# A Mamba layer's y-transposes and projection queued behind the next tile's first products, and its segment sums with the triangle as the stationary operand

## The chip, the cores and the metric

One core of one Trainium2 chip runs the whole program, eight layers in one launch. The metric is the device time in microseconds (us), the median of the runs. TensorE (PE) multiplies, VectorE (DVE), ScalarE (ACT) and GpSimd (POOL) do the rest; each works through its own queue in order and waits there on semaphores.

## The reference

Eight layers act on x, 1024 tokens of 256 features (4 sequences of 256): RWKV, mixture of experts, Mamba, mixture of experts, attention, mixture of experts, attention, mixture of experts, each on a layer norm of x and added to x. Only the third is touched:

```python
proj = x @ in_proj_w.T                      # gate 512, hBC 640, dt 8
hBC = silu(causal_conv4(hBC)); h, Bm, Cm = split(hBC)      # 8 heads of 64; state 64
dt = softplus(dt + dt_bias); A_d = -exp(A_log) * dt
L[i, j] = exp(sum(A_d[i+1 .. j]))           # segment sums, lower triangle
Y = (C B^T * L) @ (h * dt)  +  C @ state * exp(cumsum(A_d))  +  D * h
yf = Y * silu(gate)
x  = x + (norm_w * yf * rsqrt(mean(yf^2) + eps)) @ out_proj_w.T
```

## The kernel before

Mamba's tokens are worked in 8 tiles of 128 (`TILES`; two tiles, `h` 0 and 1, to each of 4 sequences `b`). First come the input projections and the convolution of everything; then a loop over the tiles, to which the change belongs. It is written out once for each engine, and the engines meet through semaphores. A tile t passes through:

- TensorE `head_work(t)`: four transposes of h into bank 0 (key htok, L563); C times B into bank 2 (gm, L567); in an even tile the transpose of B into bank 7 (btok, L572) and a suffix sum into bank 6 (L574), in an odd one a prefix sum into bank 6 (L577); then the segment sums of 8 heads, four heads in each of banks 3 and 4 (seg, L583). For a head, GpSimd's `decays` (L1667) has made `m1` = triangle times the head's 128 values, and TensorE multiplies it with the other triangle.
- ScalarE `head_work(t)`: copies htok, btok, takes the exponentials (L979 to L998).
- VectorE `mixing(t)`: masks gm (L1363, which frees bank 2), then 8 products `mt` (L1375) that wait for the exponentials.
- TensorE `outputs(t)`: a state product or the product with the state (L593 or L597, bank 6), then 16 matmuls into bank 5 (ydiag, L601).
- VectorE: y = ydiag + D h (L1387, "y(t)" below), in an odd tile two more operations (L1392, L1395), then times the gate into `yf` (L1397).
- TensorE `turn_y(t)`: four transposes of yf into bank 1 (L609). VectorE `turned(t)`: times the norm weights into yfT (L1348). TensorE `project(t)`: 8 matmuls into bank 7 (L616). VectorE `residual(t)`: adds into X (L1354) and counts up x_ready.
- ScalarE squares yf for the norm (L1015), GpSimd makes the D h term `dh` (L1678), `hdec` (L1684), and `rms(t)` (L1696, L1697).

Into this loop the start of the next layer is woven. After tiles 2, 4 and 6 VectorE norms a finished pair of tiles (`ln`: statistics L1155 to L1160, then L1165 after GpSimd's power L1632). After tiles 3, 5 and 7 TensorE transposes such a pair (`turn_pair`, `ln_T`, L435) into banks 0 and 1, and ScalarE copies them out (`xT_copy`, L878) right after the square of that tile.

A bank is taken by `claim(pe, bank, key, freed_by)`: it makes TensorE's queue wait until the bank's *last* user in TensorE's order has been read. The order of the queue so decides what is waited for. In the loop of before, TensorE's iteration t is head_work(t+1), outputs(t), project(t-1), turn_y(t), turn_pair in 3, 5 and 7. VectorE's is y(t) to yf(t), mixing(t+1), turned(t), residual(t-1), ln in 2, 4 and 6. GpSimd's is dh(t), hdec(t) if t is even, decays(t+2), rms(t-1), and the power of ln in 2, 4 and 6; its dh(t) waits for y(t-1). ScalarE's is head_work(t+1), the state's copy if t is even, the square of tile t, and the two copies in 3, 5 and 7.

Of the kernel before, what the change touches and what calls it, by code (L numbers as in the profile page):

```python
# [26 lines left out]
P = 128  # L27
B, T, D = 4, 256, 256
TILES = B * T // P
# [3 lines left out]
MH, MP, MN = 8, 64, 64  # L33
# [22 lines left out]
def build(nc, a, out):  # L56
    with ExitStack() as ctx:
# [26 lines left out]
        ident, tri_gt, tri_le, tri_lt, ones = (mats[:, i, :] for i in range(5))  # L84
# [195 lines left out]
        def claim(pe, b, key, freed_by):  # L280
            if free_at[b] is not None:
                pe.wait_ge(*free_at[b])
            free_at[b] = freed_by
            used[b] += 1
            fills[key] = b, used[b]
            return bank[b]
# [58 lines left out]
        def eager_next(layer):  # L345
            return layer in (RWKV, MOE0, MAMBA) and layer + 1 < LAYERS
# [79 lines left out]
        def _(pe):  # L426
# [50 lines left out]
            def turn_pair(layer, b):  # L477
                for t in pair(b):
                    ln_T(layer, t)
# [49 lines left out]
            def mamba():  # L529
                layer = MAMBA  # L530
                pe.wait_ge(w_in["mamba"], 32)
                for t in range(EARLY_SEQ * HALVES):
                    dt_proj(layer, t)
                turn_pair(layer, B - 1)
                for t in pair(B - 1):
                    dt_proj(layer, t)
                for b in range(B):
                    xb_ = xT[:, :, b, 1:T + 1]
                    for i in range(3):
                        bk = 2 + 3 * (b % 2) + i  # L540
                        p = claim(pe, bk, ("conv", b, i), (ms["tap"], 3 * CHUNKS * b + 2 * CHUNKS + 2 * i + 2))
                        for j in range(2):
                            lo = ME + (2 * i + j) * P if i < 2 else 2 * ME + j * MN
                            m = P if i < 2 else MN
                            for c in range(DC):
                                ins = mm(p[0:m, j * T:(j + 1) * T], mb_in[:, c, lo:lo + m], xb_[:, c, :],  # L546
                                         start=(c == 0), stop=(c == DC - 1))
                        ins.then_inc(full[bk], 1)
                    for h in range(HALVES):
                        t = b * HALVES + h  # L550
                        p = claim(pe, TPB[h], ("gate", t), (ms["sg"], t + 1))
                        for c in range(DC):
                            ins = mm(p[:, :], xcols(t)[:, c, :], mb_in[:, c, 0:ME], start=(c == 0), stop=(c == DC - 1))
                        ins.then_inc(full[TPB[h]], 1)

                def head_work(t):
                    b, h = t // HALVES, t % HALVES
                    lo = h * P

                    pe.wait_ge(ms["cvs"], 2 * (b + 1))  # L560
                    p = claim(pe, TPB[0], ("htok", t), (ms["htok"], t + 1))
                    for c in range(MC):
                        ins = nc.tensor.transpose(p[:, c * P:(c + 1) * P], hs[:, c, b, lo:lo + P], ident)  # L563
                    ins.then_inc(full[TPB[0]], 1)

                    p = claim(pe, 2, ("gm", t), (ms["gm"], t + 1))
                    ins = mm(p[:, 0:P], bc[:, 0, b, lo:lo + P], bc[:, 1, b, lo:lo + P], start=True, stop=True)  # L567
                    ins.then_inc(full[2], 1)
                    pe.wait_ge(ms["ad"], 1)
                    if h == 0:  # L570
                        p = claim(pe, 7, ("btok", b), (ms["btok"], b + 1))
                        nc.tensor.transpose(p[:, 0:MN], bc[:, 0, b, lo:lo + P], ident[0:MN, 0:MN]).then_inc(full[7], 1)  # L572
                        p = claim(pe, 6, ("suf", b), (ms["esuf"], b + 1))
                        mm(p[:, 0:MH], tri_gt, a_d[:, t * MH:(t + 1) * MH], start=True, stop=True).then_inc(full[6], 1)  # L574
                    else:
                        p = claim(pe, 6, ("pre", b), (ms["epre"], b + 1))
                        mm(p[:, 0:MH], tri_le, a_d[:, t * MH:(t + 1) * MH], start=True, stop=True).then_inc(full[6], 1)  # L577

                    pe.wait_ge(ms["m1"], MH * (t + 1))
                    for q in range(2):  # L580
                        p = claim(pe, 3 + q, ("seg", t, q), (ms["L"], 2 * t + q + 1))
                        for i in range(4):
                            ins = mm(p[:, i * P:(i + 1) * P], m1[:, t % 2, 4 * q + i, :], tri_le, start=True, stop=True)  # L583
                        ins.then_inc(full[3 + q], 1)

                def outputs(t):
                    b, h = t // HALVES, t % HALVES
                    lo = h * P
                    if h == 0:
                        pe.wait_ge(ms["hdec"], b + 1)  # L590
                        pe.wait_ge(ms["btok"], b + 1)
                        p = claim(pe, 6, ("state", b), (ms["st"], b + 1))
                        mm(p[0:MN, :], btok, hdec, start=True, stop=True).then_inc(full[6], 1)  # L593
                    else:
                        pe.wait_ge(ms["st"], b + 1)
                        p = claim(pe, 6, ("yoff", b), (ms["y1"], b + 1))
                        mm(p[:, :], bc[:, 1, b, lo:lo + P], mst, start=True, stop=True).then_inc(full[6], 1)  # L597
                    p = claim(pe, 5, ("ydiag", t), (ms["y"], t + 1))
                    for i in range(MH):
                        pe.wait_ge(ms["mt"], MH * t + i + 1)  # L600
                        ins = mm(p[:, i * MP:(i + 1) * MP], mt[:, i, :], htok[:, t % 2, i * MP:(i + 1) * MP],  # L601
                                 start=True, stop=True)
                    ins.then_inc(full[5], 1)

                def turn_y(t):
                    pe.wait_ge(ms["yf"], t + 1)
                    p = claim(pe, TPB[1], ("yfT", t), (ms["yfT"], t + 1))
                    for c in range(MC):
                        ins = nc.tensor.transpose(p[:, c * P:(c + 1) * P], yf[:, c * P:(c + 1) * P], ident)  # L609
                    ins.then_inc(full[TPB[1]], 1)  # L610

                def project(t):
                    pe.wait_ge(ms["yfT"], t + 1)
                    p = claim(pe, 7, ("mbo", t), (x_ready, layer * TILES + t + 1))
                    for c in range(MC):
                        ins = mm(p[:, 0:D], yfT[:, c, :], mb_out[:, c, :], start=(c == 0), stop=(c == MC - 1))  # L616
                    ins.then_inc(full[7], 1)

                head_work(0)
                for t in range(TILES):  # L620
                    if t + 1 < TILES:
                        head_work(t + 1)
                    outputs(t)
                    if t >= 1:
                        project(t - 1)
                    turn_y(t)
                    if t in (3, 5, 7) and eager_next(layer):
                        turn_pair(layer + 1, (t - 3) // 2)
                project(TILES - 1)

            def dt_proj(layer, t):
# [510 lines left out]
        def _(dve):  # L1142
# [161 lines left out]
            def mamba():  # L1304
# [39 lines left out]
                def turned(t):  # L1344
                    dve.wait_ge(*filled(("yfT", t)))
                    if t >= 1:
                        dve.wait_ge(*filled(("mbo", t - 1)))
                    V.tensor_tensor(yfT, filled_bank(("yfT", t))[:, :].rearrange("p (c n) -> p c n", c=MC),  # L1348
                                    mb_norm[:, :].unsqueeze(2).to_broadcast([P, MC, P]), ALU.mult).then_inc(ms["yfT"], 1)
# [29 lines left out]
                for t in range(TILES):  # L1379
# [17 lines left out]
                    V.tensor_tensor(yf, yf, sg[:, t, :], ALU.mult).then_inc(ms["yf"], 1)  # L1397
                    if t + 1 < TILES:
                        mixing(t + 1)
                    turned(t)  # L1400
                    if t >= 1:
                        residual(t - 1)
                    if t in (2, 4, 6) and eager_next(layer):
                        ln(layer + 1, pair((t - 2) // 2))
                residual(TILES - 1)
# [206 lines left out]
        def _(pool):  # L1612
# [45 lines left out]
            def mamba():  # L1658
# [3 lines left out]
                def decays(t):  # L1662

                    if t >= 2:
                        pool.wait_ge(*filled(("seg", t - 2, 1)))
                    for i in range(MH):
                        G.tensor_scalar(m1[:, t % 2, i, :], tri_gt, a_d[:, t * MH + i:t * MH + i + 1], 1.0,  # L1667
                                        ALU.mult, ALU.mult).then_inc(ms["m1"], 1)

                wide = "p (h n) -> p h n"  # L1670
# [274 lines left out]
```

## Time and profile before

| what | value |
|---|---|
| median of 3 runs | 995.65 us (991.24 to 996.65) |
| the profiled execution, its own time | 990.07 us |
| its span | 988.2 us |
| mean granted TensorE clock | 0.849 of 2.4 GHz |
| TensorE matmuls busy | 760.6 us (77%) |
| VectorE busy | 601.7 us (61%) |
| ScalarE busy | 361.2 us (37%) |
| GpSimd busy | 344.8 us (35%) |

The span is the time between the first and the last instruction on the profiled core; some 2 us lie around it. Busy times of engines overlap. The Mamba tile loop runs from about 205 us to 309 us of the span; the rest belongs to layers that the change leaves alone.

### The profile page before, as it was taken

How to read it: one execution, taken by the hardware profiler on the slowest of the kernel's cores; microseconds unless marked ns; L12 is line 12 of the kernel's file. 1: busy time of each engine (PE TensorE's matmuls, PEld its weight loads, DVE VectorE, ACT ScalarE, POOL GpSimd, SP SyncE). 2: the span in 40 equal slices, each digit the busy share in tenths (PEclk: the TensorE clock that was granted, in tenths of full speed). 3: DMA queues.
4: the chain of work that ended last, by engine and by line, in shares of the span. 5: the costliest groups of instructions: out<-in, count | busy, mean ns of one | idle time of the engine just before them, and what ended most of it. 6: DMA issues, size and time to landing. Idle time of an engine off the chain costs nothing.

```text
span 988.2 us, 18675 instructions
## 1 busy us (share of the span) xinstructions
PE 760.6 (77%) x5662; PEld 572.5 (58%) x5662; DVE 601.7 (61%) x1731; ACT 361.2 (37%) x1090; POOL 344.8 (35%) x484
## 2 busy tenths in 40 slices
PE   3567999988787999789883899916879873999900
PEld 2454446667565444687772788804768761888700
DVE  6995565866554565677868344434887858344432
ACT  2211002652211000667741455503667740555400
POOL 4411001044321010333004666467523004666374
PEclk9796998999887998889985899957779975999955
DMA  8000000000004702633010455536433000565443
GB/s 320 11 1 1 1 1 0 1 1 1 1 1 193 190 0 44 83 62 62 2 44 1 144 181 182 160 99 132 85 58 62 19 28 6 159 184 182 156 112 100
DMA packets 60074, 75.79 MB, mean 77 GB/s; under 512 B 8528, under 2 KB 52568, under 8 KB 59364
## 3 DMA queue, kind: packets, MB, share of 16 engines
q1 hardware_dynamic: 50768, 49.46, 18.8%
q0 software_dynamic: 9216, 25.18, 9.0%
q8 instruction: 51, 0.84, 0.4%
q14 instruction: 39, 0.32, 0.1%
HBM read 50.75 MB, written 23.86 MB: 75 GB/s over the span
## 4 chain that ended last, share of the span: by engine, by line
PE 57%; DVE 22%; issue 7%; ACT 5%; POOL 4%; DMA 4%; SPq 1%; DVEq 0%; POOLq 0%; ACTq 0%
PE bank L498 11%; PE bank L838 9%; PE bank L851 6%; PE bank L821 3%; POOL early L1747 3%; PE bank L546 2%; PE bank L684 2%; PE bank L712 2%; PE bank L583 2%; PE bank L730 2%; PE bank L673 2%; ACT late L1069 2%; DMA early<-grouped_y,slot 2%; DVE early L1534 2%; PE bank L435 2%
## 5 line engine op out<-in xcount | busy, mean ns | idle before, releaser
L1734 POOL DMA_INDIRECT late<-normed_x,tok x128 | 121.2, 947 | 63.2 <-PE bank L821 54.0
L1632 POOL TENSOR_TENSOR rstd<-ve,neghalf 128x2 f32<-128x2 f32 (+1 forms) x27 | 20.6, 762 | 327.5 <-DVE ve L1160 327.5
L498 PE MATMUL bank<-early,xT 128*128 128x512 f32 x256 | 120.0, 624 | 0.0
L838 PE MATMUL bank<-arena,late 128*128 x512 | 109.3, 337 | 0.0
L878 ACT ACTIVATE xT<-bank 128x256 f32<-128x256 f32 x64 | 24.4, 389 | 210.3 <-PE bank L435 209.9
L1564 DVE TENSOR_TENSOR late<-late,bank 128x96 f32<-128x96 f32 x128 | 32.6, 254 | 107.9 <-ACT late L1119 106.6
L1431 DVE TENSOR_TENSOR late<-bank,late 128x384 f16<-128x384 f32 x128 | 71.2, 556 | 25.8 <-ACT late L1069 25.6
L498 PEld LDWEIGHTS bank<-early,xT 128*128 128x128 f32 x256 | 49.8, 200 | 61.0 <-issue 53.0
L838 PEld LDWEIGHTS bank<-arena,late 128*128 128x128 f32 x512 | 81.8, 193 | 4.9 <-issue 2.5
L1113 ACT ACTIVATE late<-bank 128x256 f32<-128x256 f32 x128 | 49.0, 383 | 93.4 <-PE bank L821 93.4
L712 PE MATMUL bank<-mats,late 128*128 128x128 f32 x384 | 71.6, 300 | 12.3 <-ACT late L1061 11.7
L730 PE MATMUL bank<-vt,late 128*128 128x17 bf16 x1920 | 68.5, 172 | 14.6 <-DVE late L1446 14.0
L730 PEld LDWEIGHTS bank<-vt,late 128*128 128x128 f16 x1920 | 68.3, 98 | 18.5 <-issue 15.4
L851 PE MATMUL bank<-arena,late 96*128 x256 | 76.7, 382 | 0.0
L1747 POOL DMA_INDIRECT early<-grouped_y,slot x64 | 61.1, 955 | 42.2 <-DMA grouped_y<-late 23.7
L435 PE MATMUL bank<-mats,xn 128*128 128x128 f32 x128 | 31.8, 359 | 56.2 <-DVE xn L1165 41.0
L1069 ACT ACTIVATE late<-bank 128x384 f16<-128x384 f32 x128 | 63.6, 497 | 24.7 <-PE bank L712 24.5
L1061 ACT ACTIVATE late<-bank,nmax 128x256 f32<-128x256 f32 x128 | 61.0, 477 | 0.0
L1597 DVE SCALAR_TENSOR_TENSOR X<-early,wts,X 128x256 f32<-128x256 f32 x64 | 32.0, 500 | 46.4 <-DMA early<-grouped_y,slot 45.1
L1290 DVE SCALAR_TENSOR_TENSOR acc<-bank,cmb,acc 128x256 f32<-128x256 f32 x96 | 41.6, 478 | 30.0 <-PE bank L498 29.8
L821 PE MATMUL bank<-mats,late 128*128 128x128 f32 x256 | 50.8, 280 | 8.4 <-DMA late<-normed_x,tok 7.9
L712 PEld LDWEIGHTS bank<-mats,late 128*128 128x128 f32 x384 | 43.9, 153 | 21.3 <-ACT late L1061 18.7
(239 smaller groups left out, 1659.2 us busy)
## 6 DMA issues: line engine op xcount, KB each, us to landing
grouped_y<-late SPq DMA_DIRECT2D x128, 128.0 KB, 1.8
arena<-in_gu_w SPq DMA_DIRECT2D x1, 6144.0 KB, 19.1
early<-q_parts SPq DMA_DIRECT2D x48, 128.0 KB, 4.9
arena<-in_dn_w SPq DMA_DIRECT2D x1, 3072.0 KB, 32.7
q_parts<-late SPq DMA_DIRECT2D x16, 192.0 KB, 2.1
early<-in_f_w SPq DMA_DIRECT2D x1, 2048.0 KB
normed_x<-xn SPq DMA_DIRECT2D x16, 128.0 KB, 1.8
late<-normed_x,tok POOLq DMA_INDIRECT x128, 2.9
```

The lines of the kernel that those rows point to most:

```text
L435: ins = nc.tensor.transpose(p[:, c * P:(c + 1) * P], xn[:, t, c * P:(c + 1) * P], ident)
L498: ins = mm(p[:, :], xcols(t)[:, c, :], f0_w[:, c, pair * 512:(pair + 1) * 512], start=(c == 0), stop=(c == DC - 1))
L712: ins = nc.tensor.transpose(p[:, c * P:(c + 1) * P], pexp[:, n % 3, c * P:(c + 1) * P], ident)
L730: ins = mm(bank[bk][:, lo:lo + VW], w[:, n % 3, c * P:(c + 1) * P], vt[:, seq % 3, l, h * NG + g, :], start=(k == 0), stop=(k == len(todo) ...
L821: ins = nc.tensor.transpose(bank[k][:, i * P:(i + 1) * P], xb[:, c % 4, i * P:(i + 1) * P], ident)
L838: ins = mm(bank[2 + k][:, 0:2 * FI], xbT[:, k, i, :], gu_w[:, i, bass.ds(e, 2 * FI)], start=(i == 0), stop=(i == DC - 1))
L851: mm(bank[6 + k][:, 0:D], hT[:, k, :], dn_w[:, bass.ds(e, D)], start=True, stop=True).then_inc(s["down"], 1)
L1061: nc.scalar.activation(pexp[:, n % 3, P:3 * P], p[:, P:3 * P], ACT.Exp, bias=nmax[:, n % 4, 1:2]).then_inc(as_["exp"], 1)
L1069: nc.scalar.activation(p_hi[:, n % 3, :], filled_bank(("turn", n))[:, 0:3 * P], ACT.Copy).then_inc(as_["hi"], 1)
L1431: V.tensor_tensor(p_lo[:, n % 3, :], filled_bank(("turn", n))[:, 0:3 * P], p_hi[:, n % 3, :], ALU.subtract).then_inc(as_["lo"], 1)
L1734: G.indirect_dma_start(out=xb[:, j % NXB, :], out_offset=None, in_=xn_d[:], in_offset=bass.IndirectOffsetOnAxis(ap=tok[:, j:j + 1], axis=0 ...
L1747: G.indirect_dma_start(out=yg[:, i % NYG, :], out_offset=None, in_=yg_d[:], in_offset=bass.IndirectOffsetOnAxis(ap=slot[:, i:i + 1], axis= ...
```

## The change

TensorE's iteration t becomes head_work(t+1), turn_y(t-1), outputs(t), project(t-1), turn_pair. VectorE does residual(t-1) before turned(t). For the segment sums, the triangle tri_gt is now the stationary operand and m1, made with the other triangle, is the moving one, so that four heads go through in one matmul of 512 columns; before, each head's m1 was stationary, and tri_le moved, 128 columns at a time. The wait for m1 is split in two.

```diff
-                    pe.wait_ge(ms["m1"], MH * (t + 1))
                     for q in range(2):
+                        pe.wait_ge(ms["m1"], MH * t + 4 * q + 4)
                         p = claim(pe, 3 + q, ("seg", t, q), (ms["L"], 2 * t + q + 1))
-                        for i in range(4):
-                            ins = mm(p[:, i * P:(i + 1) * P], m1[:, t % 2, 4 * q + i, :], tri_le, start=True, stop=True)
-                        ins.then_inc(full[3 + q], 1)
+                        mm(p[:, :], tri_gt, m1[:, t % 2, 4 * q:4 * q + 4, :], start=True, stop=True).then_inc(full[3 + q], 1)
...
                 for t in range(TILES):
                     if t + 1 < TILES:
                         head_work(t + 1)
+                    if t >= 1:
+                        turn_y(t - 1)
                     outputs(t)
                     if t >= 1:
                         project(t - 1)
-                    turn_y(t)
                     if t in (3, 5, 7) and eager_next(layer):
                         turn_pair(layer + 1, (t - 3) // 2)
+                turn_y(TILES - 1)
                 project(TILES - 1)
...
                     if t + 1 < TILES:
                         mixing(t + 1)
-                    turned(t)
                     if t >= 1:
                         residual(t - 1)
+                    turned(t)
                     if t in (2, 4, 6) and eager_next(layer):
                         ln(layer + 1, pair((t - 2) // 2))
...
                     for i in range(MH):
-                        G.tensor_scalar(m1[:, t % 2, i, :], tri_gt, a_d[:, t * MH + i:t * MH + i + 1], 1.0,
+                        G.tensor_scalar(m1[:, t % 2, i, :], tri_le, a_d[:, t * MH + i:t * MH + i + 1], 1.0,
                                         ALU.mult, ALU.mult).then_inc(ms["m1"], 1)
```

## Rows read from the trace of the kernel before

**Rows 1.** Busy time in the tile loop's stretch: length, engines (x instructions), granted clock, DMA.

```profile
204.00:309.00 105.00, 81.70 (x452) 66.15 (x453) 61.20 (x144) 29.94 (x67) 38.81 (x79) 0.87 0.00 1
```

**Rows 2.** Waits in that stretch: waiter <- releaser: us in total, times, longest.

```profile
PE bank L609 <- DVE late L1397: 10.5, 5, 4.3
...
PE bank L572 <- DVE X L1354: 3.9, 2, 2.0
```

**Rows 3.** The chain in order of time (start, us, what): y(t) of the eight tiles.

```profile
215.76 0.70 DVE late L1387
...
224.02 0.70 DVE late L1387
...
233.91 0.70 DVE late L1387
...
245.96 0.70 DVE late L1387
...
263.26 0.70 DVE late L1387
...
273.71 0.70 DVE late L1387
...
290.63 0.70 DVE late L1387
...
298.93 0.69 DVE late L1387
```

**Rows 4.** The timeline after y(3) (start, us, engine, line, operation [idle before <-releaser]).

```profile
245.76 1.95 PE L616 MATMUL bank<-early,late 128*128 128x256 f32 x8
...
248.42 0.69 DVE L1397 TENSOR_TENSOR late<-late,arena 128x512 f32<-128x512 f32 x1
249.03 0.28 DVE L1363 TENSOR_TENSOR arena<-bank,mats 128x128 f32<-128x128 f32 x1
...
249.68 0.19 ACT L1015 ACTIVATION_READ_ACCUMULATOR late<-late 128x1 f32 x1
250.08 0.39 ACT L878 ACTIVATE xT<-bank 128x256 f32<-128x256 f32 x1 [0.21 <-PE bank L435]
...
253.75 0.66 PE L435 MATMUL bank<-mats,xn 128*128 128x128 f32 x2 [3.71 <-DVE late L1348]
```

**Rows 5.** The timeline after y(4).

```profile
264.60 0.28 DVE L1363 TENSOR_TENSOR arena<-bank,mats 128x128 f32<-128x128 f32 x1
...
267.62 0.48 DVE L1354 SCALAR_TENSOR_TENSOR X<-bank,mrs,X 128x256 f32<-128x256 f32 x1
268.02 0.74 DVE L1155 BATCH_NORM_STATS2 st<-X 128x6 f32<-128x256 f32 x2
...
268.25 0.24 PE L572 MATMUL bank<-mats,arena 64*128 64x64 f32 x1 [1.95 <-DVE X L1354]
...
270.20 1.50 DVE L1165 TENSOR_SCALAR xn<-X,mv,rstd 128x256 f32<-128x256 f32 x2 [0.88 <-POOL rstd L1632]
```

**Rows 6.** The chain in order of time: pieces on TensorE.

```profile
181.02 3.63 PE bank L553 x8
...
212.79 1.00 PE bank L593 x2
...
217.89 0.44 PE bank L563 x4
...
219.12 1.89 PE bank L583 x16
...
254.41 0.85 PE bank L563 x4
...
256.51 3.61 PE bank L583 x16
```

**Rows 7.** Single microseconds, columns as in Rows 1; the first figure after the engines is the granted clock.

```profile
257.00:258.00 1.00, 1.00 (x7) 1.00 (x6) 0.00 (x0) 0.00 (x0) 0.00 (x0) 0.50 0.00 0
...
267.00:268.00 1.00, 0.00 (x0) 0.00 (x0) 1.00 (x3) 0.00 (x0) 0.00 (x0) 1.00 0.00 0
```

## The prediction, made before the changed kernel was run

> **What bounds the kernel now.** I first read the busy times in the tile loop's stretch: TensorE is busy 81.7 of 105 us [rows 1], VectorE 61.2. TensorE comes nearest to filling the loop, and leaves 23 us. The waits say on whom it waits: its y-transposes wait 10.5 us for yf, and the transpose of B waits 3.9 us for a residual [rows 2]; after y(3) the norm transposes wait 3.71 us for `turned` [rows 4]. The chain in order of time shows the loop as a hand-over between two engines: VectorE's y(t) starts when TensorE's ydiag(t) ends, and TensorE works towards ydiag(t+1) from what VectorE then frees. So I take the loop apart by the starts of y [rows 3]. The seven periods are 8.26, 9.89, 12.05, 17.30, 10.45, 16.92 and 8.30 us. The two long ones are those with a turn_pair, after y(3) and y(5). All below is counted in us from the y(t) that opens a period.
>
> **TensorE's pieces.** From the first h-transpose to the next y takes 224.02 - 217.89 = 6.13 at the full granted clock, and 263.26 - 254.41 = 8.85 at half [rows 3, 6]; 257 to 258 us shows 0.50 there [rows 7], the lower of the clock's two levels (1.2 of 2.4 GHz). The difference, 2.7, is what one such fall costs. It followed TensorE's wait of 3.71 in one case. A wait of 1.95 in 266 to 268 us left the clock at 1.00 [rows 5, 7], one of the same kind before tile 4 did not.
>
> **The segment sums.** 16 instructions of 128 columns took 1.89, or 118 ns each [rows 6]. Now there are 4 of 512 columns, the same 2048 columns in all. Eight 512-column matmuls took 3.63, 454 ns each, so 1.82 for four; the two in L593 took 1.00, so at most 2.00 [rows 6]. At half clock 3.61 becomes perhaps 3.5. I take 0.07 saved a tile, nearly nothing, bounded by +0.2 and -0.1 a tile. GpSimd's m1 costs the same with either triangle, and it is made long before, so the split wait gains nothing. The Trainium skill, "TensorE: Matmul & The Clock Gate", on what overlaps in packing, says that a weight load overlaps a running matmul only if the row group differs, and its LDWEIGHTS section puts 128 columns at about 107 ns. By it twelve loads fewer a tile would give 1.3 us, an estimate from that page; the row, with 118 ns from one matmul to the next, leaves no room for such a load.
>
> **The move of turn_y.** TensorE no longer waits for yf (ready at 1.4 in an even period, 3.15 in an odd one) before head_work(t+2). The transposes still cost their 0.44, only later. What is next to be late? Each claim in head_work must be read again.
> - Bank 2: gm(t+2) needs VectorE's masking of gm(t+1), which comes right after yf(t). It ends at 249.31 - 245.96 = 3.35 in an odd period [rows 3, 4] and at 264.88 - 263.26 = 1.62 in an even one [rows 3, 5]. So the wait for yf comes back at once, 0.2 later, and only the h-transposes (0.44) are moved ahead of it.
> - Bank 0, after tiles 3 and 5: the h-transposes must wait until ScalarE has copied the first norm transpose, and ScalarE does that only after squaring yf: 3.91 for the square [rows 4], plus 0.39, so 4.35. In the changed order GpSimd is making m1 when the odd tile's add runs, which can cost a further 0.3 to 0.4; I take 4.7.
> - Bank 7, even t with t of 2 or more: the transpose of B needs residual(t-1). It was at 4.36 [rows 3, 5], behind `turned` (0.60 start to start); now the residual goes first, so at 3.75, and the transpose 0.63 later, at 4.4 instead of 5.0.
>
> **Period by period, after.**
> - After y(0): gm at 1.65, then 6.13 - 0.44 = 5.69, turn_y 0.44: 7.8, against 8.26. Saves 0.4.
> - After y(1): gm at 3.4, the same two: 9.4 to 9.5, against 9.89. Saves 0.5.
> - After y(3) and y(5): 4.7, then 8.85 (half clock) and 0.45 for turn_y: 14.0, against 17.30 and 16.92. Saves 3.3 and 2.9. At full clock 4.7 + 6.13 + 0.44 = 11.3, which saves 6.0 and 5.6. TensorE is idle from about 1 (project takes until 1.75 from ydiag's end [rows 4], but y starts late here, below) to 4.7, as long as the 3.71 after which the clock was low. I take half clock.
> - After y(2) and y(4) the change costs. VectorE's queue is turned(t), then ln, then y(t+1). Turned(t) now waits for turn_y(t), which stands behind head_work(t+2): 4.4 + 0.56 + 1.85 + 0.44 = 7.25, where it started at 3.75. Queued behind it are the statistics, at 7.25 + 0.6 = 7.85, and from their start to the end of ln is 271.70 - 268.02 = 3.7 [rows 5], so that y(t+1) starts at 11.5 although ydiag(t+1) is done near 10.3. GpSimd's dh(t+1) waits behind the same ln's power, and is ready within those 3.7. If the clock falls in the 1.8 of idle before 4.4, add some 1.4: 12.9. One of the two waits of this kind brought a fall before; I let one do so: 12.9 against 12.05 and 11.5 against 10.45. Loses 0.9 and 1.05.
> - After y(6): no head_work follows; VectorE's own chain with ln (8.30) is as before, 0.
> - After y(7): turn_y(7) now claims bank 1 behind the norm transposes, which ScalarE copies after the square: 0.76 + 2 x 0.39 = 1.55 later than yf, while the 0.66 of transposes [rows 4] no longer stands between `turned` and project(7). Loses 0.9.
> - Segment sums ahead of y(0): 0.1.
>
> Sum: 0.4 + 0.5 - 0.9 + 3.3 - 1.05 + 2.9 + 0 - 0.9 + 0.1 = 4.35 us. No DMA is issued in the moved steps. The later layers start from x_ready and move as a whole, the expert weights' load too. Against the profiled execution's 990.07 that gives 985.7; that execution lies 5.6 under the median, so by the median I subtract the same from 995.65: 991.3.
>
> **The rivals.**
> 1. *The forecast*, half clock after y(3) and y(5): 991.3. Its own range is 989.5 (no fall in the even periods) to 993. For it: 3.71 us of idle gave half clock. 0.52.
> 2. *The clock holds* in one or both turn_pair periods, as it did through the 1.95 us of idle near 267 [rows 5, 7]: 2.7 each, so 988.6 with one and 985.9 with both, 984.5 if the even periods hold too. Against it stands the idle of about 3.7. 0.26.
> 3. *The gains cancel*: the norm chain behind turn_y costs 2.5 in both periods (half clock), and odd periods pay the 0.4 of contention and the slower 2.00 a tile for the sums. 4.35 less 1.4, less 1.4: 1.5 saved, 994. 0.09.
> 4. *Slower: the clock stays at half from y(2) to y(7)*, because each period there has its gap of 1.8 to 3.7. Then also the state product and ydiag (3.0 together at full clock) double: odd periods 14.0 + 3.0 = 17.0, even ones, by TensorE, 4.4 + 2 x 5.46 + 0.9 = 16.2 [rows 3, 5]. The four come to 66.4 against 56.7 before; with the rest some 10 slower, 1005. It decides against the change once more than half of the doubled stretch is at 1.2 GHz. Against it: the clock came back before ydiag in every tile seen. 0.09.
> 5. *The sums cost by instruction, not by column*: four at 118 ns instead of sixteen, 1.42 a tile on a piece that lies on the path in every period: 11 more, 980. The 454 ns of a 512-column matmul speak against it [rows 6]. 0.04. The rule of the Trainium skill on weight loads, cited above, points this way.
>
> **From these the numbers.** Predicted 991.3. Range: down to 983, which takes in rival 2, and up to 997, which takes in rival 3 and the median's own scatter (991.24 to 996.65). Left out are rivals 4 and 5 and a little scatter, under 0.2. About 0.5% (5 us) is what a measurement of this kernel can tell from no change. The forecast lies 0.4% below before, so most of it is "same": of 0.52 I give 0.16 to faster and 0.36 to same; rival 2 is faster (0.23 of 0.26); rival 3 same; rival 4 slower; rival 5 faster. Faster 0.43, same 0.48, slower 0.09.
>
> **What the profile after would show.** TensorE's wait for L1397 gone, in its place gm (L567) waiting for L1363, and after y(3) and y(5) the h-transposes (L563) waiting for ScalarE's L878 until about 4.7. VectorE's `turned` idle for TensorE's y-transposes until 7.25 after y(2) and y(4), and y(3), y(5) following ln directly. Four seg matmuls in 1.8 us. The periods as listed. I would be wrong if the first h-transpose after y(3) came well before 4.3, if y(3) started with ydiag's end, or if the granted clock in those stretches were other than 0.50.

## The result and the profile after

The changed kernel took 986.08 us in the median (979.16 to 989.83, 4 runs) against 995.56 us (991.24 to 996.65, 4 runs): a ratio of 0.9896, 95% interval 0.9863 to 0.9928. It is faster by 1.0%, some 10 us. The forecast was 991.3 us, 0.4% faster, in a range of 983 to 997; the measured time lies in that range, but outside the narrower 989.5 to 993 that the prediction gives to its own mechanism. The profiled execution took 985.55 us, its span is 983.8.

The chain in order of time after the change (start, us, what): y(t) of the eight tiles.

```profile
216.89 0.70 DVE late L1387
...
224.69 0.70 DVE late L1387
...
234.12 0.70 DVE late L1387
...
245.58 0.68 DVE late L1387
...
259.00 0.70 DVE late L1387
...
270.46 0.68 DVE late L1387
...
282.92 0.70 DVE late L1387
...
291.21 0.69 DVE late L1387
```

The last residual, after and then before, from the timeline:

```profile
301.27 0.48 DVE L1354 SCALAR_TENSOR_TENSOR X<-bank,mrs,X 128x256 f32<-128x256 f32 x1 [3.94 <-PE bank L614]
```

```profile
308.08 0.48 DVE L1354 SCALAR_TENSOR_TENSOR X<-bank,mrs,X 128x256 f32<-128x256 f32 x1 [4.01 <-PE bank L616]
```

The differences between the starts of y, beside those of before [rows 3] and the forecast; "end" is from y(7) to the last residual (301.27 - 291.21; before, 308.08 - 298.93).

| us after | y0 | y1 | y2 | y3 | y4 | y5 | y6 | sum | end |
|---|---|---|---|---|---|---|---|---|---|
| before | 8.26 | 9.89 | 12.05 | 17.30 | 10.45 | 16.92 | 8.30 | 83.17 | 9.15 |
| forecast | 7.8 | 9.4 | 12.9 | 14.0 | 11.5 | 14.0 | 8.3 | 77.9 | 10.05 |
| after | 7.80 | 9.43 | 11.46 | 13.42 | 11.46 | 12.46 | 8.29 | 74.32 | 10.06 |

The loop and its end are 8.85 - 0.91 = 7.9 us shorter. Four entries and the end came out within 0.1 us; the three that missed (y2, y3, y5) are those into which I had put a stretch at half clock.

The waits in the loop's stretch after (waiter <- releaser: us, times, longest).

```profile
DVE late L1348 <- PE bank L607: 13.1, 5, 3.0
...
PE bank L563 <- ACT xT L878: 6.5, 2, 3.2
...
PE bank L607 <- ACT xT L878: 3.7, 1, 3.7
...
PE bank L572 <- DVE X L1354: 3.6, 2, 1.8
...
PE bank L567 <- DVE arena L1363: 2.5, 2, 1.3
```

TensorE's wait for yf [rows 2] is gone, and each wait foretold in its place is there: gm for its mask (1.3), the h-transposes for ScalarE's norm copies (3.2), the last turn_y for the same (3.7), and `turned` for the y-transposes that now stand behind head_work (3.0). The timeline after y(2), where the change costs:

```profile
241.37 0.69 DVE L1348 TENSOR_TENSOR late<-bank,mb_norm 128x512 f32<-128x512 f32 x1 [3.00 <-PE bank L607]
241.97 0.74 DVE L1155 BATCH_NORM_STATS2 st<-X 128x6 f32<-128x256 f32 x2
...
244.16 1.50 DVE L1165 TENSOR_SCALAR xn<-X,mv,rstd 128x256 f32<-128x256 f32 x2 [0.88 <-POOL rstd L1632]
...
245.58 0.67 DVE L1387 TENSOR_TENSOR late<-bank,arena 128x512 f32<-128x512 f32 x1
```

`turned` starts 7.25 us after y(2), as worked out, the norm follows it, and y(3) follows the norm with no wait for TensorE shown. After y(3):

```profile
247.01 0.80 DVE L1395 TENSOR_TENSOR late<-late 128x512 f32<-128x512 f32 x1
247.84 0.74 DVE L1397 TENSOR_TENSOR late<-late,arena 128x512 f32<-128x512 f32 x1
...
249.16 0.19 ACT L1015 ACTIVATION_READ_ACCUMULATOR late<-late 128x1 f32 x1
...
249.76 1.09 PE L563 MATMUL bank<-mats,arena 128*128 128x128 f32 x4 [3.23 <-ACT xT L878]
```

The h-transposes start at 4.18; I had taken 4.7. And the granted clock, in single microseconds, two of the idle and then one of the sums (columns as in [rows 1]):

```profile
247.00:248.00 1.00, 0.00 (x0) 0.00 (x0) 0.95 (x2) 0.00 (x0) 1.00 (x2) 1.00 0.00 0
248.00:249.00 1.00, 0.00 (x0) 0.00 (x0) 1.00 (x4) 0.38 (x1) 0.92 (x3) 0.77 0.00 0
...
252.00:253.00 1.00, 1.00 (x3) 0.48 (x3) 1.00 (x4) 0.18 (x1) 1.00 (x3) 0.50 0.00 0
```

### The profile page after: what moved, and what is told of

It is laid out like the page before. It is cut to its first block, busy times and chain, and to the rows that moved or that the text cites. A ratio compares the mean times of both kernels' runs of the same rounds, so it can differ in the third digit from the quotient of the medians.

```text
span 983.8 us, 18491 instructions
## 1 busy us (share of the span) xinstructions
PE 762.0 (77%) x5566; PEld 564.5 (57%) x5566; DVE 601.8 (61%) x1731; ACT 359.7 (37%) x1090; POOL 346.6 (35%) x484
## 4 chain that ended last, share of the span: by engine, by line
PE 56%; DVE 21%; issue 7%; ACT 5%; POOL 5%; DMA 4%; SPq 1%; DVEq 0%; POOLq 0%; ACTq 0%
PE bank L498 11%; PE bank L838 9%; PE bank L851 6%; PE bank L821 3%; POOL early L1747 3%; PE bank L546 2%; DMA early<-grouped_y,slot 2%; PE bank L712 2%; PE bank L684 2%; PE bank L582 2%; ACT late L1069 2%; PE bank L730 2%; DVE early L1534 2%; PE bank L673 2%; PE bank L845 1%
## 5 line engine op out<-in xcount | busy, mean ns | idle before, releaser
L1569 DVE COPY late<-bank 128x256 f32<-128x256 f32 x128 | 54.3, 424 | 2.4 <-PE bank L851 1.1
```

The lines of the kernel that those rows point to most:

```text
L1569: V.tensor_copy(yb[:, c % NXB, :], bank[6 + k][:, 0:D]).then_inc(s["yb"], 1)
```

## The experiments

Twelve runs were made: ten new kernels, and the kernels before and after once more. The ratio is to the kernel before and comes from all executions of a run; the periods come from the one execution of it that was profiled.

| us after | y0 | y1 | y2 | y3 | y4 | y5 | y6 | sum | end | ratio (95%) |
|---|---|---|---|---|---|---|---|---|---|---|
| before_again | 8.26 | 9.89 | 12.06 | 17.37 | 10.45 | 16.96 | 8.29 | 83.28 | 9.15 | 1.0001 (0.9975 to 1.0026) |
| after_again | 7.81 | 9.43 | 11.46 | 12.45 | 11.46 | 12.46 | 8.29 | 73.36 | 10.05 | 0.9903 (0.9867 to 0.9939) |
| seg_only | 11.36 | 9.82 | 10.39 | 17.37 | 10.38 | 16.82 | 8.30 | 84.44 | 9.15 | 1.0022 (0.9996 to 1.0048) |
| order_only | 7.87 | 9.51 | 11.52 | 12.46 | 11.52 | 12.47 | 8.30 | 73.65 | 10.06 | 0.9907 (0.9868 to 0.9945) |
| pair_first | 9.86 | 9.89 | 10.44 | 11.59 | 12.06 | 14.35 | 8.30 | 76.49 | 10.51 | 0.9937 (0.9913 to 0.9962) |
| residual_first | 11.31 | 9.89 | 9.85 | 17.80 | 9.86 | 17.30 | 8.30 | 84.31 | 9.08 | 0.9994 (0.9975 to 1.0014) |
| copies_first | 7.81 | 9.43 | 11.45 | 9.43 | 11.45 | 9.44 | 8.29 | 67.30 | 8.58 | 0.9860 (0.9820 to 0.9899) |
| norm_first | 11.06 | 9.43 | 11.92 | 10.91 | 13.75 | 10.91 | 8.30 | 76.28 | 8.38 | 0.9857 (0.9812 to 0.9901) |
| gm_last | 6.76 | 8.10 | 12.02 | 12.42 | 14.81 | 11.33 | 8.29 | 73.73 | 9.71 | 0.9884 (0.9852 to 0.9917) |
| btok_last | 8.10 | 9.44 | 9.78 | 13.70 | 9.78 | 13.89 | 8.30 | 72.99 | 9.67 | 0.9855 (0.9821 to 0.9889) |
| all_three | 6.77 | 8.10 | 10.78 | 9.07 | 10.79 | 9.07 | 8.30 | 62.88 | 9.28 | 0.9752 (0.9705 to 0.9799) |
| all_four | 6.43 | 8.09 | 8.46 | 9.35 | 8.36 | 9.45 | 8.30 | 58.44 | 8.62 | 0.9703 (0.9673 to 0.9732) |

**Do the periods repeat?** Both kernels once more, unedited.

> The kernel before once more, as a second profile of it. Theory 1 (the periods of the tile loop are set by waits and the clock in it, and repeat): y(0) to y(7) is 83 us within 2, the ratio 1.000 within 0.003, and executions differ by up to 5 us outside the loop. Rival (the loop itself scatters, and the first profile was a lucky or unlucky one): y(0) to y(7) differs by 3 us or more from 83.2.

> The changed kernel once more. Theory 1: y(0) to y(7) is 74.3 us within 2, plus up to 1.5 where an even period's 1.8 us of idle brings half clock; ratio 0.989 to 0.993. Rival (part of the measured ratio of 0.9896 was scatter of few runs): ratio 0.993 to 0.996, as 4.4 us of span in the first profiles say.

They do: 83.28 after 83.17, each period within 0.1. The changed kernel's 73.36 differs from 74.32 in one place: after y(3), 12.45 for 13.42, by where the half clock begins. TensorE waited 3.23 us for ScalarE's copy in both. In after the clock fell in that wait (0.77 from 248 to 249 us), ahead of the h-transposes at 249.76. In after_again the h-transposes started at 248.48, and the clock was at 1.00 until 250, 1.5 us into TensorE's work:

```profile
250.00:251.00 1.00, 1.00 (x2) 0.34 (x1) 1.00 (x2) 0.05 (x1) 1.00 (x3) 0.54 0.00 0
```

Of the ten executions of after_again four took 977.9 to 980.5 us and six 985.5 to 991.6. The two profiles of the changed kernel, of 985.55 and 978.40 us, differ by 7.2 us of span: 1.3 ahead of y(0), 1.0 from y(0) to the last residual, 4.9 behind it. For the other executions no trace shows where the time went.

**The two halves of the change.** seg_only has the sums' edit without the order's, order_only the reverse:

```diff
-                        for i in range(4):
-                            ins = mm(p[:, i * P:(i + 1) * P], m1[:, t % 2, 4 * q + i, :], tri_le, start=True, stop=True)
-                        ins.then_inc(full[3 + q], 1)
+                        mm(p[:, :], tri_gt, m1[:, t % 2, 4 * q:4 * q + 4, :], start=True, stop=True).then_inc(full[3 + q], 1)
```

> The kernel before with the segment sums in the new form alone (triangle stationary, 4 matmuls of 512 columns a tile, the split wait), in the old order. Theory 1 (the whole gain is the order's): 0.07 us a tile, some 0.6 us in all, ratio 0.999 to 1.001; the eight y(t) periods stay within 0.2 us of before (8.2, 9.8, 12.0, 17.2, 10.4, 16.8, 8.3) where the granted clock is the same. Rival (the new sums bring a gain of their own, as the measured gain of some 10 us is more than the 7.9 us by which the tile loop of the profiled run was shorter): ratio 0.997 or less, with the sums shorter than 1.8 us a tile or a higher granted clock.

> The kernel before with the new order alone (turn_y(t-1) behind head_work(t+1), residual before turned), the segment sums in the old form. Theory 1: the same periods as the changed kernel, 7.9, 9.5, 11.5, 13.5, 11.5, 12.5 to 13.5, 8.3 us, y(0) to y(7) about 75 us instead of 83, ratio 0.989 to 0.993. Rival (the sums' form matters): half of the gain at most, ratio 0.995 or more.

Order alone gives a gain that can't be told from the whole, 0.9907 against 0.9896 and 0.9903; the sums alone give nothing that can be told (1.0022). Tile by tile, order_only is 0.06 to 0.08 us longer than the changed kernel after y(0), y(1), y(2) and y(4). That is the price of the old form, 1.89 against the chain's row of after:

```profile
219.42 1.82 PE bank L582 x4
```

In seg_only the 11.36 after y(0) is a half clock there that neither profile of before has; residual_first and norm_first have it too, pair_first in part.

**Where in the order?** pair_first is the kernel before with one line moved, residual_first with VectorE's swap alone:

```diff
-                    turn_y(t)
                     if t in (3, 5, 7) and eager_next(layer):
                         turn_pair(layer + 1, (t - 3) // 2)
+                    turn_y(t)
```

> The kernel before with one edit: turn_pair ahead of turn_y(t), so that the norm transposes no longer claim bank 1 behind yfT. Theory 2 (nearly all that the change won lies after y(3) and y(5), where turn_pair waited for turned, and the rest of the move is worth about 1 us): periods of 11.3 us there at full clock and 13.9 at half, instead of 17.3 and 16.9; all others as before (8.3, 9.9, 12.05, 10.45, 8.3); the end 10.0; y(0) to y(7) 72 to 77 us, ratio to before 0.990 to 0.995. Rival (the gain comes from turn_y standing behind head_work): those two periods stay above 15 us, ratio 0.997 or more.

> The kernel before with VectorE's residual(t-1) ahead of turned(t) alone. Theory: the transpose of B is released 0.6 us sooner after y(2) and y(4) (11.4 and 9.85 us instead of 12.05 and 10.45), while turn_pair waits 0.4 longer for turned after y(3) and y(5): about 0.4 us in all, not to be told from none, ratio 0.998 to 1.001. Rival (that swap carries a good part of the gain): ratio 0.996 or less.

pair_first brings 0.9937, 6 of the 10 us (by the interval, 4 to 9). In its profile the gain lies in the two turn_pair periods: 34.2 us of before become 25.9. Against that stand 1.4 us lost at the end and 1.6 by a half clock after y(0). Its turn_y waits for the same copies as the h-transposes do in the changed kernel:

```profile
250.67 0.63 PE L609 MATMUL bank<-mats,late 128*128 128x128 f32 x4 [2.75 <-ACT xT L878]
```

So most of what the change won is that turn_pair no longer claims bank 1 behind `turned`. That head_work covers turn_y is worth less, but not nothing. The changed kernel's two periods come to the same 25.9 us only because its clock fell in both, and pair_first's in one: after y(3) pair_first took 11.59 us at full clock, where the changed kernel would take about 10.6 (worked out below), 1 us less. It also gains 0.5 after each of y(0) and y(1), where pair_first gains nothing. And at full clock the period after y(2) takes 10.44 here against 11.46 in the changed kernel: the forecast's loss by the norm chain, seen alone. The swap of residual and turned gives 0.6 after y(2) and y(4) at full clock and takes back 0.4 to 0.5 after y(3) and y(5), as expected; beside the new order it is needed: without it the transpose of B would wait for residual(t-1), that for turned(t), and that for turn_y(t), which stands behind the transpose in TensorE's queue. That is read from the code: the new order without the swap was not run.

**The waits that the change left, one at a time.** Four single edits of the changed kernel: ScalarE's copies ahead of its wait for yf; VectorE's ln ahead of turned; gm's product, or the transpose of B, behind the segment sums.

```diff
 # copies_first (ScalarE)
+                    if t in (3, 5, 7) and eager_next(layer):
+                        for k in pair((t - 3) // 2):
+                            xT_copy(layer + 1, k)
                     act.wait_ge(ms["yf"], t + 1)
...
-                    if t in (3, 5, 7) and eager_next(layer):
-                        for k in pair((t - 3) // 2):
-                            xT_copy(layer + 1, k)
 # norm_first (VectorE)
-                    turned(t)
                     if t in (2, 4, 6) and eager_next(layer):
                         ln(layer + 1, pair((t - 2) // 2))
+                    turned(t)
```

> The changed kernel, with ScalarE's two norm copies (after tiles 3, 5, 7) placed ahead of the wait for yf and its square. Theory 1 (what remains of the long odd periods is the claim of bank 0 behind those copies, and the half clock that the idle brings; the end is late by the claim of bank 1): gm can go at 3.3 after y(3) and y(5) instead of 5.3, and with the clock kept the periods are 9.3 us instead of 12.5 to 13.4; from y(7) to the last residual 8.5 instead of 10.06. In all 8 us less, ratio to before 0.982. Rival (the clock stays low there anyway, or GpSimd's m1 and hdec become late): periods of 11.5 or more, ratio 0.987 or more.

> The changed kernel, with VectorE's ln in tiles 2, 4, 6 ahead of turned(t). Theory 1 (after y(2) and y(4) the norm chain stands behind turned(t), which waits 3 us for turn_y(t)): those periods go from 11.46 to 10.2 us and end with ydiag, the 3.00 us waits of turned disappear, the period after y(6) is 8.3 to 8.5; some 2 us less in all, ratio to before 0.988 to 0.989. Rival (the periods are TensorE's own, and the norm only fills its idle time): 11.4 as they were.

> The changed kernel, with the gm product placed last in head_work, behind the segment sums. Theory 1 (after y(0) and y(1) TensorE waits 1.25 us for the masking of gm, because one bank holds it): periods 6.1 and 8.2 us instead of 7.8 and 9.4; after y(2) and y(4) gm's 0.42 now stands between the residual and turn_y, so 11.9 instead of 11.46; 2 us less in all. Rival (another hand-over, such as mt or the exponentials, ends right behind it): the first two periods stay above 7.4 and 9.1.

> The changed kernel with the transpose of B placed last in head_work, behind the segment sums. Theory 1 (after y(2) and y(4) the residual frees bank 7 at 4.4, and all of head_work and turn_y, turned and ln stand behind it): turn_y ends at 5.5 instead of 7.2, the periods become 9.7 us instead of 11.46 at full clock and TensorE's wait of 1.79 for the residual disappears; others as in the changed kernel; 3.5 us less, ratio to before 0.987. Rival (GpSimd or ScalarE end the chain right behind): 11 us or more.

copies_first: 9.43 for 12.5 to 13.4, the end 8.58, and TensorE's clock at 1.00 from y(0) to y(7); the gain is less than expected, a ratio of 0.986 for 0.982. From y(0) to the last residual its profile is 8.5 us shorter than the changed kernel's, as foretold, but the profiled execution (972.91 us) is the fastest of six; four of the others took 981.4 to 985.0, and no trace shows where. Its timeline after y(3) at 247.24 shows the next releasers, the mask of gm and, just ahead of the state product at 253.63, GpSimd's hdec:

```profile
248.54 0.63 PE L563 MATMUL bank<-mats,arena 128*128 128x128 f32 x4 [0.35 <-ACT xT L878]
...
250.51 0.48 PE L567 MATMUL bank<-arena 64*128 64x128 f32 x2 [1.34 <-DVE arena L1363]
...
252.49 1.09 POOL L1684 TENSOR_TENSOR arena<-arena,dsc 128x512 f32<-128x512 f32 x1
```

norm_first: the waits of turned are gone and y follows ydiag, but the period after y(2) took 11.92, not 10.2, and the one after y(4) 13.75. The cause is the clock. In its chain after y(4) the turn_y, the product with the state and ydiag took 0.85, 2.00 and 3.62 where 0.44, 1.05 and 1.94 are usual; take these excesses and the sums' 0.50 away and 10.2 is left, the expected value. Its loop and end, 84.7 us, are no shorter than the changed kernel's 84.4, so the loop of this profile doesn't account for its ratio of 0.9857. Its chain, and the granted clock over the 11 us from 266:

```profile
267.22 0.85 PE bank L607 x4
268.07 2.00 PE bank L595 x2
270.07 3.62 PE bank L599 x16
```

```profile
266.00:277.00 11.00, 11.00 (x36) 7.74 (x34) 5.38 (x9) 1.20 (x3) 5.88 (x13) 0.53 0.00 0
```

gm_last: 6.76 and 8.10; the first is TensorE's own work without a gap, of which my 6.1 had left out one of its two sets of four transposes. After y(2) 12.02, 0.56 lost where 0.44 was expected; 14.81 after y(4) is half clock again. btok_last: 9.78 twice, where 9.7 was expected; but after y(3) and y(5) it took 13.70 and 13.89, which I had expected as in the changed kernel (13.4 and 12.5), as the clock was at half there for some 7 us in both. The four ratios lie too close to rank them by, and the interval of each overlaps with the changed kernel's, so that none of the four edits is shown to shorten the program by itself beyond what the change did; what is shown is which wait each takes away.

**Together.**

> The changed kernel with all three edits: copies ahead of the square, ln ahead of turned, gm last. Theory 1: periods 6.1, 8.2, 10.6, 9.2, 10.6, 9.2, 8.4, y(0) to y(7) 62 us instead of 73 to 74, the end 8.5 instead of 10.06; 13 us less than the changed kernel, ratio to before 0.977. Rival (the later layers give it back by their clock): y(0) to y(7) 62 us, but a ratio above 0.982.

> The kernel with all three edits, with the transpose of B last in head_work as well, and ln ahead of turned only in tiles 2 and 4. Theory 1: periods 6.8, 8.1, 8.8, 9.1, 8.8, 9.1, 8.3, y(0) to y(7) 59 us instead of 62.9, the end 8.6 instead of 9.3; 4.6 us less than with three, ratio to before 0.971. Rival (VectorE's 7.6 us of work a tile and its order now set the pace): even periods of 9.5 or more.

all_three is 2.5% below before, all_four 3.0% (966.12 us median), both by their intervals faster than the changed kernel as well. The end of all_three took 9.28 us where 8.5 was expected. Busy times between y(0) and y(7), of all_four and of the changed kernel:

```profile
221.16:279.60 58.44, 56.14 (x295) 38.46 (x293) 51.76 (x121) 18.74 (x48) 33.90 (x67) 1.00 0.00 1
```

```profile
216.89:291.21 74.32, 60.62 (x295) 40.88 (x293) 51.72 (x120) 19.72 (x48) 34.10 (x67) 0.93 0.00 1
```

TensorE is now busy 96% of the loop at full clock; VectorE's 51.8 of 58.4 us come next. The even periods took 8.4 where I had written 8.8.

**The rest of the program.** From the last residual of Mamba to the last sum of the expert layer behind it took 84.1 and 84.2 us in the two profiles of before, 85.9 in after, but 82.0 in after_again (381.0 - 299.01):

```profile
L1290 DVE SCALAR_TENSOR_TENSOR acc<-bank,cmb,acc x96: 469/476/487, 97.7 to 381.0; 128x256 f32<-128x256 f32 x96
```

The stretch of 360 to 370 us, in after and then in after_again:

```profile
360.00:370.00 10.00, 8.17 (x22) 5.11 (x23) 1.47 (x4) 1.69 (x5) 0.00 (x0) 0.56 0.01 2
```

```profile
360.00:370.00 10.00, 9.05 (x30) 4.88 (x31) 2.33 (x6) 1.04 (x3) 0.00 (x0) 1.00 0.01 2
```

A fall of the clock that one execution has there and the other has not is of the size of these 4 us, in code that the change does not touch (an estimate: 8.17 us of TensorE's work at 0.56 is 3.6 us more than at 1.00). Both profiles of before have it as well; before_again, as long after its last residual at 311.31:

```profile
370.00:380.00 10.00, 8.76 (x20) 5.42 (x21) 0.00 (x0) 1.28 (x4) 0.00 (x0) 0.51 0.00 0
```

seg_only and residual_first took 84, order_only and pair_first 86, the six others 80 to 83. All that follows the last residual took 680.1 and 680.9 us in the profiles of before, 682.5 and 677.6 in the changed kernel's: no gain can be read there. None is needed either. The loop and its end are 7.9 us shorter in after and 8.9 in after_again, and the interval of the ratio, 7.2 to 13.6 us, takes in both. Whether the changed kernel's executions meet that fall less often is not shown.

## Why the prediction was right, and where its sizes were off

- **The segment sums, nearly nothing.** Right: 1.82 us for 1.89, and 1.0022 for them alone. Rival 5 is refuted. The Trainium skill, "TensorE: Matmul & The Clock Gate", in its walk through a matmul's phases, also says that weight loads are pulled ahead of running matmuls when they go to the background buffer. The 118 ns from one 128-column matmul to the next agree with that; had the twelve loads been paid, the new form would have gained the 1.3 us a tile of the prediction's estimate, not 0.07.
- **gm takes the place of the wait for yf.** Right: 7.80 and 9.43, and gm_last removes the wait.
- **Bank 0 behind ScalarE's copies.** Right in kind, shown by copies_first. The size of the wait was off: 4.18 for 4.7 after y(3) and y(5), because VectorE's add took 0.80 beside GpSimd's m1: less than the 0.97 that it took before after y(3), where I had put 0.3 to 0.4 on top of it. The half clock cost what I had put in after y(3) (13.42 against 4.18 + 6.02 + 0.44 = 10.64 at full clock, so 2.8), but 1.8 after y(5), where it began only at the sums. Together 2.1 us of the miss.
- **The norm chain behind turn_y.** Right: 11.46 twice, against the 10.44 and 10.45 without it, and btok_last and norm_first each take the wait away. The 1.4 us for a half clock in one of the two was wrong: TensorE's idle of 1.8 left the clock at 1.00 in both periods of after, after_again, order_only and copies_first. This is the largest single term of the miss.
- **The end.** Right, 0.91 lost.
- **Rivals.** Rival 3 fell. Rival 4's claim against itself, that the clock always came back before ydiag, is refuted by norm_first and gm_last, where after 1.8 and 2.2 us of idle it stayed at half for some 10 to 13 us; in norm_first that cost 3.5 us in one period. It never held through the loop. Rival 2 names the time that came out, 985.9 us with the clock held in both turn_pair periods, but not what happened: the clock fell in both, for a shorter stretch than I had priced. That the measured 986.1 lies on its figure is luck, and it lies within the stated range only by the room made there for rival 2.

The step that failed is the one about the clock: I priced each fall as present for its whole length, from too few cases: 1.4 us after y(2), 1.0 after y(5). With the two waits that were each 0.5 shorter than thought they are 3.4 us, nearly all of the difference between 4.35 and the loop's 7.9. The forecast of the median missed by 5.2 us; where the other 1.7 lie is not shown, and with an interval of 7.2 to 13.6 us on the gain they need no cause of their own.

## What to carry to other kernels

In an order written by hand, a bank's wait belongs to the last user ahead of it in the queue: read every claim again after a move, and look first for the cheap one that stands behind a slow chain (here one line, 6 of 10 us). A gain of this kind hands the wait to the next releaser at once; with four such releasers taken away as well, the gain was three times that of the change. Price a fall of the clock as a case of its own, between nothing and its full length, and repeat the profile before you let it decide.

## What the runs showed of the hardware

- The same idle of TensorE did different things to its clock: 1.8 us of it left the clock at 1.00 after y(2) and y(4) in four profiles of the new order; 1.8 and 2.2 us were followed by half clock for 10 us and more after y(4) in norm_first and gm_last, and in gm_last 1.96 us after y(2) were not. In the wait of 3.23 us after y(3) the clock fell within the wait in after, and only 1.5 us into the work behind it in after_again.
- In the changed kernel's tile after y(3), VectorE's two instructions that read two SBUF tiles each (an add and a product) met GpSimd's making of m1: VectorE's took 0.80 and 0.74 (0.69 alone), GpSimd's eight 3.73 us instead of 2.87 to 3.04, one of them 799 ns against a median of 395. Before, the same add met GpSimd's `dh` instead, which had started first each time, and VectorE paid (0.97 after y(3), 1.31 after y(5), the rows below). The Trainium skill, "SBUF — State Buffer", on who interferes with whom, says that a VectorE instruction with two SBUF inputs contends with a GpSimd one that reads SBUF, that the port pair they share is an exclusive lock, and that the order of issue decides who blocks; these rows agree.

```profile
274.88 1.04 POOL L1678 TENSOR_TENSOR arena<-arena,rows 128x512 f32<-128x512 f32 x1
275.17 1.31 DVE L1395 TENSOR_TENSOR late<-late 128x512 f32<-128x512 f32 x1
```
